# A decoder block's self attention: x split by token tile, first projection by chunk, projection matmuls at other places of a head group

### What is the reference?

```python
x = layernorm(x + attn(x, Wq, Wk, Wv, Wo))     # below
x = layernorm(x + cross(x, ctx, mask))
x = layernorm(x + experts(x))

def attn(x, Wq, Wk, Wv, Wo):
    q, k, v = (proj(W) for W in (Wq, Wk, Wv))          # (x @ W.T) by heads
    q = q * cos + rotate_half(q) * sin
    k = k * cos + rotate_half(k) * sin
    att = softmax(q @ k.T / sqrt(32) + causal_mask)
    return (att @ v).transpose(0, 2, 1, 3).reshape(B, T, D) @ Wo.T
```

### Which lines change?

Weights and x of batch 0 are loaded by chunk into separate places (the weights into the tile rows, which holds no rows until later), each chunk is split as it lands, and the first projection runs chunk by chunk. The load and the split of wo come after group 0. x of later batches is split by token tile, tiles 0 and 1 in the third group of the batch before, tiles 2 and 3 in the fourth. The v copy moves from ScalarE to VectorE. The projection matmuls of the next group stand at other places. The loop over the middle batches is written out.

```diff
-        w_raw = p_t[:, :, :].rearrange("p h n -> p (h n)")   # three slots
+        staged = rows[:, :, :].rearrange("p t d -> p (t d)")
...
+        def x_places(b, i):
+            if b == 0:
+                return x_raw[:, i, :], x_sp[:, 0, i, :], x_sp[:, 1, i, :]
+            some = slice(i * P, (i + 1) * P)
+            return x_raw[:, :, some], x_sp[:, 0, :, some], x_sp[:, 1, :, some]
...
-                with eng.Fori(1, B - 1) as b:
-                    for hg in range(HG):
-                        body(b, hg, False, False)
+            for b in range(B):
                 for hg in range(HG):
+                    body(b, hg, b == 0 and hg == 0, b == B - 1 and hg == HG - 1)
...
@@ sync
-                sp.dma_start(x_raw[:, :, :], xT[0]).then_inc(x_in, 16)
-                for n in range(W_LOADS): ...
+                for c in range(DC):
+                    sp.dma_start(x_raw[:, c, :], xT[0, :, c, :]).then_inc(chunk_in[c], 16)
+                    sp.dma_start(w_places(c)[0], wqkvT[:, c, :]).then_inc(chunk_in[c], 16)
+                sp.dma_start(cos_t[:, :, :], rope[0]).then_inc(tables_in, 16)
+                sp.dma_start(sin_t[:, :, :], rope[1]).then_inc(tables_in, 16)
+                sp.dma_start(wo_places()[0], woT).then_inc(wo_in, 16)
+                for b in range(1, B):
+                    sp.wait_ge(x_lo, b * TT)
                     sp.dma_start(x_raw[:, :, :], xT[b]).then_inc(x_in, 16)
+                    if b == 1:
+                        sp.wait_ge(w_lo, DC + 1)
+                        sp.dma_start(rows[:, :, :], x).then_inc(rows_in, 16)
@@ gpsimd, in a group
+                    if hg == HG - 1 and not last:
+                        lo_x(b + 1, 2)
+                        lo_x(b + 1, 3)
                     if not first:
                         lo_out(g - 1, (hg - 1) % HG)
+                    if hg == HG - 2 and b < B - 1:
+                        lo_x(b + 1, 0)
+                        lo_x(b + 1, 1)
                     if not last:
                         lo_q(g + 1)
-                    if hg == HG - 2 and not (isinstance(b, int) and b == B - 1):
-                        lo_x(b + 1)
@@ scalar (hi_x stands at the same places as lo_x)
+                def hi_x(b, i):
+                    if b >= 1:
+                        act.wait_ge(x_in, b * 16)
+                        act.wait_ge(projected, (b * HG - 1) * TT + i + 1)
+                    src, hi, _ = x_places(b, i)
+                    nc.scalar.activation(hi, src, ACT.Copy).then_inc(x_hi, 1)
...
-                            if n == 1 and not last:
-                                keep_v(g + 1, (hg + 1) % 2)
                             if n == 2 * GH + 1 and not last:
                                 hi_q(g + 1)
+                    if g == 0:
+                        hi_wo()
+
+                for c in range(DC):
+                    act.wait_ge(chunk_in[c], 32)
+                    hi_x(0, c)
+                    src, hi, _ = w_places(c)
+                    nc.scalar.activation(hi, src, ACT.Copy).then_inc(w_hi, 1)
@@ vector
+                for c in range(DC):
+                    dve.wait_ge(x_hi, c + 1)
+                    src, hi, lo = x_places(0, c)
+                    nc.vector.tensor_tensor(lo, src, hi.bitcast(F32), ALU.subtract).then_inc(x_lo, 1)
+                    lo_w(c, w_places(c))
@@ rotate
                     nc.vector.tensor_copy(two_hi, twice(src)).then_inc(k_hi, 1)
+                    if g >= 2:
+                        dve.wait_ge(summed, g - 1)
+                    nc.vector.tensor_copy(v[:, g % 2, :, :], proj_ps[:, :, QK:GW]).then_inc(v_copied, 1)
@@ vector, end of a group
                     if not last:
                         rotate(g + 1)
+                    if g == 0:
+                        lo_w(DC, wo_places())
@@ tensor, project
-                    for tt, c, n in products[start:stop]:
+                    for tt, c, n in (products if g >= 1 else by_column)[start:stop]:
+                        if g == 0 and tt == 0 and n == 0:
+                            pe.wait_ge(x_lo, c + 1)
+                            pe.wait_ge(w_lo, c + 1)
+                        elif g >= 1 and c == 0 and n == 0:
+                            pe.wait_ge((q_stacked, k_stacked)[tt % 2], g * GH - 1 + tt // 2)
+                            if hg == 0:
+                                pe.wait_ge(x_lo, g // HG * TT + tt + 1)
@@ tensor, group
-                    if hg == HG - 1 and not last:
-                        pe.wait_ge(x_lo, b + 2)
                     STEP = 5
                     for n in range(2 * TT):
                         scores(g, n // 2, n % 2)
-                        if n == 1 and not last:
-                            pe.wait_ge(q_stacked, g * GH + GH)
-                            pe.wait_ge(k_stacked, g * GH + GH)
-                        if n >= 1 and not last:
-                            project(g + 1, (hg + 1) % HG, (n - 1) * STEP, n * STEP)
+                        if not last:
+                            project(g + 1, (hg + 1) % HG, n * STEP, (n + 1) * STEP)
                     if hg == 0 and not first:
                         project_out(b - 1)
-                    at = (2 * TT - 1) * STEP
+                    at = 2 * TT * STEP
+                    if not last:
+                        project(g + 1, (hg + 1) % HG, at, at + 4)
...                                                  # turns the maxima
                     if not last:
-                        project(g + 1, (hg + 1) % HG, at, at + 7)
+                        project(g + 1, (hg + 1) % HG, at + 4, len(products))
                     pe.wait_ge(maxed, g * GH * TT + GH * TT)
                     scores_t(g, 0, 0)
-                    if not last:
-                        project(g + 1, (hg + 1) % HG, at + 7, len(products))
                     scores_t(g, 0, 1)
```

More of the change, by code:

```diff
@@ L97, in self_attention @@
         den_ps = ctx.enter_context(nc.psum_tensor("den_ps", [P, 512], F32))
-        tables_in, x_in, rows_in = sem("tables_in"), sem("x_in"), sem("rows_in")
-        w_in = [sem(f"w_in{slot}") for slot in range(3)]
+        tables_in, x_in, rows_in, wo_in = sem("tables_in"), sem("x_in"), sem("rows_in"), sem("wo_in")
+        chunk_in = [sem(f"chunk_in{c}") for c in range(DC)]
         const_pool, const_ready = sem("const_pool"), sem("const_ready")
@@ L118, in self_attention, with w_places, wo_places @@
         p_at = [sum(TT - j for j in range(kc)) * P for kc in range(TT)]
-        W_LOADS = DC + 1
-        w_raw = p_t[:, :, :].rearrange("p h n -> p (h n)")
[L124 to L130, removed]
+        staged = rows[:, :, :].rearrange("p t d -> p (t d)")
+        assert DC * HG * GW + HG * D == NT * D
+        def w_places(c):
+            return staged[:, c * HG * GW:(c + 1) * HG * GW], wqkv[:, 0, c, :], wqkv[:, 1, c, :]
+        def wo_places():
+            return staged[:, DC * HG * GW:], *(wo[:, part, :, :].rearrange("p g n -> p (g n)") for part in range(2))
+        def x_places(b, i):
[3 more added lines that the diff above has]
+            return x_raw[:, :, some], x_sp[:, 0, :, some], x_sp[:, 1, :, some]
         def split_places(s):
@@ L140, in twice, with groups @@
             return src.unsqueeze(2).broadcast_to([P, TT * GH, 2, HD])
-        def groups(body, finish):
-            def run(eng):
+        def groups(body):
+            for b in range(B):
                 for hg in range(HG):
-                    body(0, hg, hg == 0, False)
-                with eng.Fori(1, B - 1) as b:
-                    for hg in range(HG):
-                        body(b, hg, False, False)
[L151 to L154, removed]
+                    body(b, hg, b == 0 and hg == 0, b == B - 1 and hg == HG - 1)
         with nc.Block() as block:
@@ L191, in _, with lo_x @@
                                         base=0, pattern=[[1, P]], channel_multiplier=-1).then_inc(const_pool, 1)
[L193 to L196, removed]
+                def lo_x(b, i):
+                    pool.wait_ge(x_hi, b * TT + i + 1)
+                    src, hi, lo = x_places(b, i)
+                    nc.gpsimd.tensor_tensor(lo, src, hi.bitcast(F32), ALU.subtract).then_inc(x_lo, 1)
                 def lo_q(g):
@@ L209, in group, with hi_wo @@
                     g = b * HG + hg
+                    if hg == HG - 1 and not last:
+                        lo_x(b + 1, 2)
+                        lo_x(b + 1, 3)
                     if not first:
                         lo_out(g - 1, (hg - 1) % HG)
+                    if hg == HG - 2 and b < B - 1:
+                        lo_x(b + 1, 0)
+                        lo_x(b + 1, 1)
                     if not last:
                         lo_q(g + 1)
-                    if hg == HG - 2 and not (isinstance(b, int) and b == B - 1):
-                        lo_x(b + 1)
-                lo_x(0)
                 lo_q(0)
-                groups(group, lambda: lo_out(NG - 1, HG - 1))(pool)
+                groups(group)
```

(52 more changed lines are left out.)

### What did one profiled run look like?

How to read it: one execution, slowest core, us unless ns; L and a number is a source line. 1 busy time by engine, 2 the same in 40 slices (tenths; PEclk the granted TensorE clock), 3 DMA queues, 4 the chain that set the end, 5 groups by cost and what they waited for, 6 DMA issues and landing times. The chain is left out here.

```text
span 1601.3 us, 25465 instructions
## 1 busy us (share of the span) xinstructions
PE 1405.1 (88%) x9093; PEld 1166.7 (73%) x9093; DVE 1009.1 (63%) x1681; ACT 656.5 (41%) x1037; POOL 258.8 (16%) x229
## 2 busy tenths in 40 slices
PE   2898998899899858999999974699999999998990
PEld 2665666666666437888888863599999999997770
DVE  4665555566556456564646356677777777775677
ACT  3334243234423424332424133466656566564222
POOL 1001002000100011010100000222222222221662
PEclk9999999999999878999999997599999999999995
DMA  6000000000000024030313030467878778784654
GB/s 275 1 1 27 1 1 27 2 1 1 1 1 1 1 79 147 20 120 27 124 42 103 1 113 33 171 237 283 290 274 282 291 273 279 278 283 163 186 173 142
DMA packets 61597, 190.41 MB, mean 119 GB/s; under 512 B 7112, under 2 KB 7116, under 8 KB 60624
## 3 DMA queue, kind: packets, MB, share of 16 engines
q1 hardware_dynamic: 48880, 147.93, 25.4%
q0 software_dynamic: 12640, 41.43, 8.8%
HBM read 156.30 MB, written 33.03 MB: 118 GB/s over the span
## 5 line engine op out<-in xcount | busy, mean ns | idle before, releaser
L415 PE MATMUL proj_ps<-wqkv,x_sp 128*128 128x384 f32 x768 | 174.2, 362 | 26.4 <-DVE wo L297 26.4
L1510 DVE TENSOR_TENSOR e_w_sp<-e_w_raw,e_w_sp 128x1024 fp32r<-128x1024 f32 x141 | 169.0, 1222 | 20.4 <-ACT e_w_sp L1468 13.9
L967 PE MATMUL c_score_ps<-ct,x_t 128*128 128x402 f32 x768 | 159.3, 360 | 0.0
L1454 POOL DMA_INDIRECT e_x_g<-x_rows,e_index x94 | 103.2, 1097 | 322.5 <-DVE e_index L1521 307.9
L1468 ACT ACTIVATE e_w_sp<-e_w_raw 128x1024 fp32r<-128x1024 f32 x141 | 146.0, 1059 | 19.9 <-DMA e_w_raw<-w_experts 19.6
L415 PEld LDWEIGHTS proj_ps<-wqkv,x_sp 128*128 128x128 f32 x768 | 134.9, 199 | 26.3 <-issue 26.3
L986 PE MATMUL c_out_ps<-cr,weigh_t 128*128 128x512 f32 (+1 forms) x624 | 147.3, 394 | 1.4 <-DVE weigh_t L826 1.4
L967 PEld LDWEIGHTS c_score_ps<-ct,x_t 128*128 128x128 f32 x768 | 140.9, 194 | 7.1 <-issue 5.3
L1569 PEld LDWEIGHTS e_gate_ps<-e_x_t,e_w_sp 128*128 128x128 f32 x1128 | 140.5, 191 | 5.9 <-DVE e_x_t L1531 1.8
L371 DVE TENSOR_REDUCE row_max<-score_ps 128x1 f32<-128x128 f32 (+3 forms) x256 | 114.3, 483 | 47.7 <-PE score_ps L448 46.0
L1569 PE MATMUL e_gate_ps<-e_x_t,e_w_sp 128*128 128x256 f32 x1128 | 142.1, 282 | 1.4 <-DVE e_x_t L1531 1.4
(11 more groups left out here) (207 smaller groups left out, 2229.1 us busy)
## 6 DMA issues: line engine op xcount, KB each, us to landing
e_w_raw<-w_experts SPq DMA_DIRECT2D x141, 512.0 KB, 5.8
y_rows<-e_y SPq DMA_DIRECT2D x47, 512.0 KB, 2.8
raw<-ctxT SPq DMA_DIRECT2D x16, 800.5 KB, 4.3
raw<-ctx_rows SPq DMA_DIRECT2D x16, 768.0 KB, 4.7
x_raw<-xT SPq DMA_DIRECT2D x4, 1024.0 KB, 5.0
rows<-x_rows SPq DMA_DIRECT2D x1, 4096.0 KB, 14.1
x_rows<-rows SPq DMA_DIRECT2D x4, 1024.0 KB, 6.1
out<-rows SPq DMA_DIRECT2D x4, 1024.0 KB, 5.2
```

Source lines behind the costliest of these rows:

```text
L415: mm = nc.tensor.matmul(proj_ps[:, tt, 0:GW], x_sp[:, xs, c, tt * P:(tt + 1) * P], wqkv[:, ws, c, hg * GW:(hg + 1) * GW], start=(c == 0 an ...
L967: mm = nc.tensor.matmul(score_ps[:, f, 0:MQ], x1_t[:, xs, c, qt * P:(qt + 1) * P], ct[:, cs, c, f * MQ:(f + 1) * MQ], start=False, stop=(c ...
L1454: nc.gpsimd.indirect_dma_start(x_g[:, par, half, :], None, x2_rows, bass.IndirectOffsetOnAxis(ap=index[:, par, half:half + 1], axis=0)).th ...
L1510: nc.vector.tensor_tensor(w_sp[:, par, part, 1, :], w_raw[:, par, part, :], w_sp[:, par, part, 0, :].bitcast(F32), ALU.subtract).then_inc( ...
```

### How long did it take before?

| | |
|---|---|
| median of 3 runs | 1604.87 us (1603.4 to 1604.93) |
| the profiled execution | 1603.19 us |
| its span | 1601.3 us |
| TensorE matmul busy | 1405.1 us (88%) |
| VectorE busy | 1009.1 us (63%) |
| ScalarE busy | 656.5 us (41%) |
| GpSimd busy | 258.8 us (16%) |
| mean granted clock | 0.941 |

### Faster or slower?

Run time went down by 2.7%.

The kernel after took 1560.16 us (median of four runs, 1559.18 to 1561.26) beside 1604.13 us before (1599.71 to 1604.93): a ratio of 0.9732, 95% interval 0.9711 to 0.9752, 44 us less. The profiled execution took 1561.06 us, its span is 1559.0 us.

A forecast was written before the change was run, and what follows sets the result against it. The prediction took TensorE to bound the attention, idling only briefly outside the start. Its terms: 1604.9 - 16 - 9 - 8 - 3 + 3 = 1572 us, between 1560 and 1586.

The forecast's parts named there:

- The start: First projection: no slot reused, fourth chunk's subtraction ends near 17.5 us, last twelve matmuls done near 20; minus 16 us.
- the loop's jump: Loop over the middle batches: the 3.5 us wait on issue, gone when unrolled; minus 3 us.
- The batch boundaries: Three waits for the low part of x, 8.6 us in total, removed by splitting by tile; minus 9 us with ScalarE delay.
- The holes of a group: Projection matmuls fill the row_max and neg_max waits; net half a microsecond in each of 15 groups; minus 8 us.
- The late split of wo: Group 1: the wo split, near 2.0 + 2.3 us, stands before ScalarE's and VectorE's stacking copies; plus 3 us.
- The way to a slower kernel: Unrolled code fetched anew costs 3.5 us issue wait in most of 15 groups, plus larger exp wait; about 1612 us.

### Why was the prediction right, and which term was too small?

The kernel was forecast at 1572 us (1560 to 1586) and took 1560.16 beside 1604.13 before: faster, as forecast, but only 0.16 us inside the range, with 44 us gained where 33 were expected. All the terms had the right sign; one was little more than half of what was measured. The main cause of the outcome is that stretches in which TensorE waited were removed. The start brought 15.9 us, the short waits inside groups 2 to 14 (of the 16 groups, 0 to 15) 9.3, and four long waits, three for the low part of x and one at the loop's jump, 21.8; the late split of wo cost 3.4. The long waits had cost more than their own length, since the granted clock fell behind them.

**The start, forecast minus 16 us.** Measured 15.65 to the first scores (31.20 us in place of 46.85). The fourth chunk was split at 18.2 us, forecast near 17.5, and the projection ended at 21.1, forecast near 20. With the first projection in its old order and begun only when all chunks were split, the kernel took 1567.63 us, 7.5 more by the medians (5.6 by the ratios, 8.4 in its trace). The v copy now stands ahead of the low part of k on VectorE and kept TensorE 6.57 us idle ahead of the turning of q and k in place of 5.34; the turning then ran through without the second wait of 1.34 us that it had before, so this cost nothing: from the end of the projection to the first scores it is 10.1 us after and 10.35 before.

**The batch boundaries and the loop's jump, forecast minus 9 and minus 3 us. This is the step that failed, in size.** The prediction priced a wait of TensorE at its length: three waits of 2.9 us, one of 3.5. In the two traces the groups concerned (3, 7 and 11, the last of a batch, and 8, behind the jump) became 24.6 us shorter, of which about 3 are the 0.7 us that every group gained: 21.8 against 12. The kernel before shows why: behind a wait of 2.9 us the granted clock had a mean of 0.61 over 408 to 411 us, behind the jump's 3.5 us it was 0.50 for six, and five projection matmuls took 1.95 us in place of 1.12. Two runs tie this down. With twelve useless matmuls in each of the three waits, the waits kept, the kernel before took 1596.72 us in place of 1603.7, the clock stayed at 1.00 behind them, and groups 3, 7 and 11 were 1.5 to 2.2 us shorter. With x split in one piece again, at its old place, the kernel after took 1576.36 us, 16.2 more, 5 to 6 us for each of three boundaries where the prediction had 3. So a boundary's price was 2.9 us of waiting, 0.4 of ScalarE's delay and about 2 of low clock. The Trainium skill, "TensorE: Matmul & The Clock Gate", section "What's actually happening", has two levels of this clock, 1.2 GHz when idle and 2.4 GHz when busy. The trace agrees, with 0.50 and 1.00 of granted clock and no settled level between (0.61 is a mean over a change).

The jump of the loop is less settled. With the loop written out alone, the kernel took 3.5 us less by its ratio (2.1 to 5.1). In its trace the group that ends in the jump was 3.7 us shorter and the one behind it, now at full clock throughout, 2.4, but group 11, where nothing was changed, was 1.2 us longer. How long the low clock lasts behind one and the same wait varies from place to place and from kernel to kernel (33.1 to 34.7 us for such a group, the jump aside), and that blurs an effect of two microseconds in one time.

**The holes of a group, forecast minus 8 us.** The prediction took half a microsecond in each of 15 groups. Measured: 0.6 to 0.8 us in each ordinary group. With the projection matmuls back at their old places, and the v copy still on VectorE, the kernel took 1569.73 us, 9.6 more. The waits for row_max and neg_max fell from 15.3 us to 2.8, and the wait for exp rose from 7.7 to 10.3, as the prediction said in kind. It also said that the v copy leaving ScalarE gives most of the latter back: with the old places the wait for exp was 5.1 us, so the copy took 2.6 us off it and the new places put 5.2 on: it gave back half. The copy was not moved alone.

**The late split of wo, forecast plus 3 us.** Measured 3.4 us in group 1 against the same group before, 4.1 against what the group would have gained. ScalarE's 1.91 us and VectorE's 2.29 us stood ahead of the stacking copies, TensorE waited 2.0 us for k_st, and here too the clock fell behind it: 0.63 over the four microseconds from 62 us, in a group that had 1.00 elsewhere. The prediction had the split and no low clock. No run took this apart, so how much of the 3.4 us each of the two makes is not shown.

```profile
58.54 2.29 DVE L298 TENSOR_TENSOR wo<-rows,wo 128x2048 fp32r<-128x2048 f32 x1 [6.57 <-ACT wo L230]
...
61.48 1.07 PE L515 MATMUL proj_ps<-ident_r,qk_sp 128*96 128x128 f32 x12 [1.97 <-DVE k_st L372]
```

**The way to a slower kernel**, fetch waits of the written-out code, didn't show: no wait on issue stood ahead of a group's first matmul in either kernel with the loop written out.

### What carries over to other kernels?

A wait of TensorE has two prices: its length, and what the matmuls behind it lose at the low clock. Before a wait is priced, look at the granted clock of the few microseconds behind it; where it is 0.5 to 0.7, add the surplus of those matmuls' time. Waits of half a microsecond with projection matmuls around them showed no such tail here (ordinary groups had 1.00 throughout), so one wait of 3 us was worth more than six of 0.5. Where short waits follow each other closely the clock can fall as well, as the last group shows (next section), so the clock has to be looked at there too. The split by token tile, whose parts ran while ScalarE and GpSimd were idle, removed both prices (16.2 us); harmless matmuls in a wait that stays recovered only the second (7.0 us).

### What did the runs show of the hardware that was not expected?

Adding 36 matmuls of 512 columns, twelve in each of three waits of TensorE, made the kernel before 7 us faster (1596.72 in place of 1603.7).

A wait of 2.8 to 2.9 us was enough to bring the granted clock to 0.50, at all nine such waits of three kernels (the one before, the same with the loop written out, and the one after with x split in one piece); it stayed there for 3 to 7 us. Two shorter gaps close together brought it down too: in group 1 after the change, 0.39 and 1.97 us idle with four matmuls between, and a mean of 0.63 over the four microseconds from 62 us on.

In the last group, which has no projection matmuls of a next group to put between its scores, waits of 0.6 us and less were enough. After the change these four stand within 3.2 us, and the granted clock is 0.50 from 497 to 513 us:

```profile
493.73 0.36 PE L465 MATMUL score_ps<-k_st,q_st 96*128 96x256 f32 x1 [0.59 <-DVE row_max L381]
...
494.63 0.39 PE L465 MATMUL score_ps<-k_st,q_st 96*128 96x256 f32 x1 [0.23 <-DVE row_max L381]
...
495.61 0.39 PE L465 MATMUL score_ps<-k_st,q_st 96*128 96x256 f32 x1 [0.27 <-DVE row_max L381]
...
496.87 0.69 PE L465 MATMUL score_ps<-k_st,q_st 96*128 96x384 f32 x1 [0.47 <-DVE row_max L381]
```

The kernel before has the same there, 0.50 from 542 to 555 us; the change left this alone.

The first matmuls of the program were slow without a low granted clock in the record: in the kernel before the twelve projection matmuls between 26 and 30 us have a median of 522 ns, those behind them 334 ns, while the granted clock is shown as 1.00 in both stretches. The same 522 ns stand at 10 to 13 us after the change, and in the kernel before at 409 to 411 us, where the clock is recorded as 0.50. With the start at 18.2 us (the first projection begun when all chunks are split) 12 matmuls fall in the first 3.8 us, with a median of 522 ns, and 38 in the next 7.4, with 334. The slow stretch goes with the first microseconds of TensorE's work, wherever they lie. That it is the low clock, unrecorded ahead of the first change, is likely by the equal 522 ns; the record itself doesn't show it.

```profile
L415 PE MATMUL proj_ps<-wqkv,x_sp x12: 337/522/657, 26.4 to 29.9; 128*128 128x384 f32 x12
...
L415 PE MATMUL proj_ps<-wqkv,x_sp x38: 334/334/373, 29.7 to 36.2; 128*128 128x384 f32 x38
```

The two lines are one tile's instructions in two stretches of the kernel before: count, least, median and longest ns, first and last start. Matmuls that run across the border of two stretches are counted in both.
